# Graph attention over sorted edges: one-hots, q and columns laid out another way

## The edit

In `attend`, the turned one-hots are built by ScalarE directly from a row of local destinations that is broadcast to all partitions, the one-hots not turned by one comparison on VectorE; q is stored in two f32r parts; the columns of q and k are ordered by heads; products and weighings take more tiles at once; several semaphore waits are gone, and the buffers of one-hots and q windows are two, not three. `project` orders the weight and bias columns, splits q in two parts, and writes the rows of local destinations. The diff, cut:

```diff
+def heads_apart(ap):
+    return ap.rearrange("p (g h d) -> p g h d", h=H, d=HD)
+def heads_inside(ap):
+    return ap.rearrange("p (g d h) -> p g h d", h=H, d=HD)
+QG = [4, 4, 4, 2]
+HALVES = (range(0, 8), range(8, 14))
-    q_rows = dram("q_rows", [N + P, 3 * D], BF16)
+    q_rows = dram("q_rows", [N + P, 2 * D], F32)
+    local_rows = dram("local_rows", [BLOCKS, P * B], BF16)
...
# project, ScalarE and VectorE
-                nc.scalar.copy(q3[:, u, 0:D], qf[:, u, :]).then_inc(hi_got, 1)
-                act.wait_ge(rest_got, i + 1)
-                nc.scalar.copy(q3[:, u, D:2 * D], qf[:, u, :]).then_inc(mid_got, 1)
+                nc.scalar.copy(q2[:, u, 0:D], qf[:, u, :]).then_inc(hi_got, 1)
...
                 if two_more:
                     affine(i + 2, u)
-                dve.wait_ge(hi_got, i + 1)
-                nc.vector.tensor_tensor(qf[:, u, :], qf[:, u, :], q3[:, u, 0:D], ALU.subtract).then_inc(rest_got, 1)
                 if not (isinstance(i, int) and i == TILES - 1):
                     low_part(i + 1, 1 - u)
...
                 nc.vector.tensor_tensor(kv[:, u, :], kv_ps[u][:, :], b_kv[:, :], ALU.add).then_inc(kv_got, 1)
-                dve.wait_ge(mid_got, i + 1)
-                nc.vector.tensor_tensor(q3[:, u, 2 * D:3 * D], qf[:, u, :], q3[:, u, D:2 * D],
+                dve.wait_ge(hi_got, i + 1)
+                nc.vector.tensor_tensor(q2[:, u, D:2 * D], qf[:, u, :], q2[:, u, 0:D].bitcast(F32),
                                         ALU.subtract).then_inc(lo_got, 1)
+                if i == 8:
+                    dve.wait_ge(rows_in, 32)
+                    nc.vector.tensor_scalar(first_row[:, :], dst_rows[:, 0:1], float(N), None, ALU.min
+                                            ).then_inc(first_got, 1)
+                    dve.wait_ge(first_got, 1)
+                    nc.vector.tensor_scalar(local_row[:, :], dst_rows[:, :], first_row[:, 0:1], None, ALU.subtract
+                                            ).then_inc(rows_got, 1)
...
# attend, SyncE
+                wait(sp, oT_got, i - 1)
+                sp.dma_start(local_wide[v][:, :], local_rows[i:i + 1, :].broadcast_to([P, P * B])
+                             ).then_inc(wide_in[v], 16)
...
# attend, VectorE
-                k = kv[u][:, 2 * pair:2 * pair + 2, 0:D]
-                nc.vector.tensor_tensor(k, k, qe_ps[(PAIRS * u + pair) % 3][:, :, :], ALU.mult).then_inc(prod_got, 1)
+                k = kv[u][:, sum(QG[:g]):sum(QG[:g + 1]), 0:D]
+                nc.vector.tensor_tensor(k, k, qe_ps[g % 2][:, 0:QG[g], :], ALU.mult).then_inc(prod_got, 1)
...
-                nc.vector.tensor_reduce(score[:, :, :], kv[u][:, :, 0:D].rearrange("p t (d h) -> p h t d", h=H), AX.X,
+                nc.vector.tensor_reduce(score[:, :, :], kv[u][:, :, 0:D].rearrange("p t (h d) -> p h t d", h=H), AX.X,
                                         ALU.add).then_inc(score_got, 1)
...
+            def one_hots(i):
+                wide = [P, B, P]
+                wait(dve, agg_done, i - 1)
+                nc.vector.tensor_tensor(onehot[i % 2][:, :, :], iota_row[:, :].unsqueeze(1).broadcast_to(wide),
+                                        local[:, i, :].unsqueeze(2).broadcast_to(wide), ALU.is_equal)
...
-                for part in parts:
+                for part in HALVES:
                     v = kv[u][:, rows, D:2 * D].rearrange("p t (d h) -> p t d h", h=H)
                     nc.vector.tensor_tensor(v, v, e, ALU.mult).then_inc(ev_got, 1)
...
+            for i in range(BLOCKS + 1):
+                if i < BLOCKS:
+                    product(i, 0)
+                if i > 0:
+                    borders(i - 1)
+                if i < BLOCKS:
+                    product(i, 1)
+                if i > 0:
+                    exponents(i - 1)
+                if i < BLOCKS:
+                    product(i, 2)
+                    product(i, 3)
+                    one_hots(i)
+                if i > 0:
+                    weigh(i - 1)
+                if i > 1:
+                    carry(i - 1)
+                if i < BLOCKS:
+                    run_maxima(i)
...
# attend, ScalarE
-                for t in tiles:
-                    last = nc.scalar.activation(onehot[u][:, t, :], iota_row[:, :], ACT.Abs,
-                                                bias=rows_of[u][:, t:t + 1], scale=-1.0)
-                nc.scalar.activation(mine, mine, ACT.Relu, bias=one[:, 0:1], scale=-1.0).then_inc(onehot_got, 1)
-                    nc.scalar.copy(onehotT[:, first:first + tiles, :],
-                                   oT_ps[g % 2][:, 0:tiles, :]).then_inc(oT_got, 1)
+            def distances(i):
+                v = i % 2
+                act.wait_ge(wide_in[v], 16 * (i // 2 + 1))
+                nc.scalar.activation(local_wide[v][:, :], local_wide[v][:, :], ACT.Abs, bias=minus_row[:, 0:1],
+                                     scale=1.0).then_inc(wide_got, 1)
+            def turned(i):
+                act.wait_ge(wide_got, i + 1)
+                wait(act, qe_put, len(QG) * i)
+                nc.scalar.activation(onehotT[:, :, :], local_wide[i % 2][:, :].rearrange("n (p t) -> n t p", t=B), ACT.Relu,
+                                     bias=one[:, 0:1], scale=-1.0).then_inc(oT_got, 1)
...
# attend, TensorE
-                        last = nc.tensor.transpose(oT_ps[g % 2][:, t, :], onehot[u][:, sum(OHG[:g]) + t, :],
-                                                   ident[:, :])
-                    for t in range(2):
-                        for part in range(3):
-                            last = nc.tensor.matmul(qe_ps[(PAIRS * u + pair) % 3][:, t, :], onehotT[:, 2 * pair + t, :],
+                for t in range(QG[g]):
+                    for part in range(2):
+                        last = nc.tensor.matmul(qe_ps[g % 2][:, t, :], onehotT[:, sum(QG[:g]) + t, :],
+                                                q_win[v][:, part * D:(part + 1) * D].bitcast(F32R), start=part == 0,
+                                                stop=part == 1)
```

More of the change, by code:

```diff
@@ L222, in load_x @@
                 sp.dma_start(xt[:, u, :], x[bass.ds(row0(i), P), :]).then_inc(x_in[u], 16)
-            rounds(sp, load_x, TILES, 2)
+            for i in range(4):
+                load_x(i // 2, i % 2)
             sp.wait_ge(zeros_set, 1)
             sp.dma_start(q_rows[N:N + P, :], zeros[:, :]).then_inc(zeros_out, 16)
+            sp.wait_ge(rows_set, 1)
+            sp.dma_start(dst_rows[0:FULL, :], dst[0:FULL * P * B].rearrange("(s e) -> s e", e=P * B)
+                         ).then_inc(rows_in, 16)
+            sp.dma_start(dst_rows[FULL:BLOCKS, 0:TAIL], dst[FULL * P * B:E].rearrange("(s e) -> s e", s=1)
+                         ).then_inc(rows_in, 16)
+            for i in range(4, TILES):
+                load_x(i // 2, i % 2)
+                if i == 12:
+                    sp.wait_ge(rows_got, 1)
+                    sp.dma_start(local_rows[:, :], local_row[:, :]).then_inc(rows_out, 16)
             sp.wait_ge(zeros_out, 16)
+            sp.wait_ge(rows_out, 16)
         @block.gpsimd
@@ L285, in _ @@
             act.wait_ge(weights_in, 16 * (3 * C + 3))
-            nc.scalar.copy(w_hi[:, :, :], w_all[:, :, :]).then_inc(w_hi_got, 1)
+            for c in range(C):
+                nc.scalar.copy(heads_apart(w_hi[:, c, 0:2 * D]), heads_inside(w_all[:, c, 0:2 * D])).then_inc(w_hi_got, 1)
+                nc.scalar.copy(w_hi[:, c, 2 * D:3 * D], w_all[:, c, 2 * D:3 * D]).then_inc(w_hi_got, 1)
             normalise(0, 0)
@@ L523, in attend @@
         run_max = sb("run_max", [P, H * B])
-        list_flags = [sb(f"list_flags{u}", [H, 2 * P + 1]) for u in range(RING)]
+        list_flags = [sb(f"list_flags{u}", [H, 2 * P + 1]) for u in range(2)]
         ends_max = sb("ends_max", [H, P, 2])
-        list_fwd = sb("list_fwd", [H, RING, 2 * P])
+        list_fwd = sb("list_fwd", [H, 2, 2 * P])
         list_max = sb("list_max", [H, P, 2])
@@ L564, in attend, with store, loads @@
         block = ctx.enter_context(nc.Block())
-        GROUPS = len(OHG)
         LAST = BLOCKS - 1
[L567 to L573, removed]
+        TABLES = 6
         @block.sync
         def _(sp):
-            def store(i, j, u):
-                wait(sp, sums_got, i + 1)
-                sp.nop(nofuse=True)
[L580 to L591, removed]
+            firsts = {}
+            def store(i):
+                u = i % RING
+                sp.wait_ge(sums_got, i + 1)
+                if i > 0:
+                    sp.wait_ge(agg_out[(i - 1) % RING], 16 * ((i - 1) // RING + 1))
+                sp.nop(nofuse=True)
+                sp.dma_start(agg_rows[bass.ds(firsts.pop(i), P), :], sums[u][:, :]).then_inc(agg_out[u], 16)
+            def loads(i):
+                v = i % 2
+                wait(sp, oT_got, i - 1)
@@ L598, in body @@
[L598 to L603, removed]
+                firsts[i] = sp.value_load(base[0:1, i:i + 1], min_val=0, max_val=N)
```

(209 more changed lines are left out.)

267 lines of the change are left out of this document (88 added, 179 removed).

## The program it belongs to

```python
h = jnp.maximum(_layernorm(x, axis=-1), 0.0)
q = (h @ Wq + bq).reshape(n, HD, HEADS) * scaling     # HD = 32, HEADS = 8
k = (h @ Wk + bk).reshape(n, HD, HEADS)
v = (h @ Wv + bv).reshape(n, HD, HEADS)
s = jnp.einsum('edh,edh->eh', q[rows], k[cols])       # rows = dst, cols = src
m = jax.ops.segment_max(s, rows, num_segments=n)
e = jnp.exp(s - m[rows])
z = jax.ops.segment_sum(e, rows, num_segments=n)
out = jax.ops.segment_sum((e / z[rows])[:, None, :] * v[cols], rows, num_segments=n)
x = x + out.reshape(n, -1) @ Wo + bo
```

## Where the time went without the edit

| | |
|---|---|
| time, median of 3 | 6539.83 us (6539.77 to 6542.34) |
| profiled execution: time, span | 6540.24 us, 6538.7 us |
| busy, PE / DVE / ACT / POOL | 4732.7 / 3685.9 / 2136.7 / 3494.7 us |
| granted clock, mean | 0.842 |
| GpSimd's gathers in `attend`, 1666 | 1690.3 us busy |

### Profiler output for the unedited kernel

How to read it: one execution, slowest core, us unless ns; L and a number is a source line. 1 busy time by engine, 2 the same in 40 slices (tenths; PEclk the granted TensorE clock), 3 DMA queues, 4 the chain that set the end, 5 groups by cost and what they waited for, 6 DMA issues and landing times. The chain is left out here.

```text
span 6538.7 us, 72268 instructions
## 1 busy us (share of the span) xinstructions
PE 4732.7 (72%) x22204; PEld 3643.5 (56%) x22204; DVE 3685.9 (56%) x7463; ACT 2136.7 (33%) x5299; POOL 3494.7 (53%) x3736
## 2 busy tenths in 40 slices
PE   4664788888888888887899999994545544554554
PEld 3443556666666666665688888883434433443443
DVE  4554899999999999998444444442222222222222
ACT  2332444444444444443555555550000000000000
POOL 1222776666666666664000000006777777777776
PEclk8776888888888888888899999997777777777777
DMA  6323766666666666664444444444444444444443
GB/s 100 113 110 95 210 198 196 196 197 198 196 197 196 197 196 198 195 197 143 173 191 192 191 192 189 190 186 128 119 121 120 119 120 119 119 119 121 119 119 109
DMA packets 430887, 1043.50 MB, mean 160 GB/s; under 512 B 135537, under 2 KB 228121, under 8 KB 405417
## 3 DMA queue, kind: packets, MB, share of 16 engines
q0 software_dynamic: 237248, 726.98, 38.4%
q1 hardware_dynamic: 132464, 308.49, 12.5%
q10 hardware_dynamic: 60792, 3.40, 1.1%
HBM read 743.19 MB, written 295.32 MB: 159 GB/s over the span
## 5 line engine op out<-in xcount | busy, mean ns | idle before, releaser
L618 POOL DMA_INDIRECT kvg<-kv_rows,src_idx x1666 | 1690.3, 1015 | 759.7 <-issue 501.7
L1326 POOL DMA_INDIRECT msg_in<-msg_rows,msg_idx x1666 | 1586.3, 952 | 556.4 <-issue 507.2
L1382 PE MATMUL sum_ps_c<-msg_in,hot 128*128 128x256 f32 x3332 | 1008.0, 475 | 1051.1 <-DMA msg_in<-msg_rows,msg_idx 1051.1
L1382 PEld LDWEIGHTS sum_ps_c<-msg_in,hot 128*128 128x128 f32 x3332 | 808.5, 247 | 1250.7 <-issue 1095.4
L1344 DVE SCALAR_TENSOR_TENSOR result<-sums_c,x_in 128x256 f32<-128x256 f32 x119 | 50.7, 426 | 1595.5 <-ACT sums_c L1370 1595.5
L871 PE MATMUL qe_ps<-q_win,onehotT 128*128 128x256 bf16 x4998 | 840.1, 338 | 5.8 <-DVE kvg L640 5.8
L646 DVE TENSOR_REDUCE score<-kvg 128x112 f32<-128x3584 f32 x119 | 785.7, 6602 | 0.0
L882 PE MATMUL sum_ps<-kvg,onehot 128*128 128x264 f32 x3332 | 765.4, 388 | 3.4 <-DVE kvg L715 3.4
L1370 ACT COPY sums_c<-sum_ps_c 128x256 f32<-128x256 f32 x119 | 44.3, 372 | 2066.7 <-PE sum_ps_c L1388 2032.4
L871 PEld LDWEIGHTS qe_ps<-q_win,onehotT 128*128 128x128 bf16 x4998 | 574.0, 119 | 206.0 <-issue 40.0
L882 PEld LDWEIGHTS sum_ps<-kvg,onehot 128*128 128x128 f32 x3332 | 625.5, 191 | 106.5 <-DVE kvg L715 5.0
(11 more groups left out here) (183 smaller groups left out, 5779.2 us busy)
## 6 DMA issues: line engine op xcount, KB each, us to landing
msg_rows<-msg SPq DMA_DIRECT2D x196, 1024.0 KB, 4.1
kvg<-kv_rows,src_idx POOLq DMA_INDIRECT x1666, 4.0
msg_in<-msg_rows,msg_idx POOLq DMA_INDIRECT x1666, 2.8
kv_rows<-kv POOLq DMA_DIRECT2D x98, 256.0 KB, 2.3
q_win<-q_rows SPq DMA_DIRECT2D x119, 192.0 KB, 4.2
q_rows<-q POOLq DMA_DIRECT2D x98, 192.0 KB, 2.4
agg_rows<-sums SPq DMA_DIRECT2D x119, 132.0 KB
x_in<-x_rows SPq DMA_DIRECT2D x119, 128.0 KB, 2.3
```

The lines of the kernel that those rows point to most:

```text
L618: pool.indirect_dma_start(out=kv[u][:, t, 0:2 * D], out_offset=None, in_=kv_rows, in_offset=bass.IndirectOffsetOnAxis(ap=src_idx[:, i, t:t ...
L1326: pool.indirect_dma_start(out=msg[u][:, t, :], out_offset=None, in_=msg_rows, in_offset=bass.IndirectOffsetOnAxis(ap=msg_idx[:, i, t:t + 1 ...
L1382: last = nc.tensor.matmul(sum_ps[u][:, :], hot[u][:, t, :], msg[u][:, t, :], start=t == 0, stop=t == B - 1 and isinstance(i, int) and i == 0)
```

## On the chip

The kernel needs nearly the same time, 0.45% more.

The changed kernel takes 6571.13 us (8 runs, 6567.23 to 6575.15); the kernel before took 6541.62 us beside it. The ratio is 1.0045, with an interval of 1.0034 to 1.0056: 0.45% slower. The profiled execution has a span of 6567.5 us, 28.8 us more than before.

A forecast was written before the change was run, and what follows sets the result against it. VectorE, busy 18.7 of 20.3 us per attention block, was taken as the bound, with GpSimd's gather issue next at 18.3 us. 6,540 - 180 (attention) - 85 (projection) + 15 (costs) = 6,290 us, between 6,180 and 6,430.

The forecast's parts named there:

- a gain of 180 us in the attention stage: Attention stage: 1.5 us less per block over 119 blocks, with GpSimd's gather issue becoming the limit, 180 us.
- 70 us net in the projection: Projection: 85 us gained over 98 tiles, against about 15 us given back by broadcast lists, comparison table and larger q rows.
- GpSimd's limit: Attention: issue of 14 gathers per block, 18.3 us, taken as 18.8 because the one-hot comparison may disturb it.
- The step that priced it: Attention's score reduction on VectorE: with columns by heads, 6.60 us falls to near 3.9 us, 2.7 us less.
- VectorE's total: Attention: VectorE's work per block falls from 18.7 us to near 17.4 us, one-hots included.
- The half microsecond of waits: Attention: VectorE's waits per block, about half a microsecond beside its 17.4 us of work.
- a gain of 0.7 us on VectorE: Attention: seven products become four and four weighings become two, about 0.7 us less per block.
- The projection's gain: Projection: q's rounding wait and the subtraction leave VectorE's chain; 0.85 of 1.4 us per tile counted, 85 us.
- The 15 us of cost: Broadcast lists, the comparison's table and larger q rows give back about 15 us.
- The way to a slower kernel that was named: Attention: reduction stays near 6.6 us, VectorE needs 20.1 us per block, kernel about 6,610 us; slower given 0.08.

## Afterwards

### Why the prediction was wrong

The prediction was 6,290 us, from a gain of 180 us in the attention stage and 70 us net in the projection. The kernel takes 6,571 us and took 6,542 us before: the attention lost 200 us, the projection gained 172 us. Of the 380 us by which the attention missed its forecast, some 200 us are the new loop of waits described first below, and some 180 us are GpSimd's limit, taken too low.

**The main cause is an idle TensorE and what it does to its own order.** The prediction took it that TensorE's lost work (14 turnings of one-hots and a third of the matmuls that expand q, per block) costs nothing, and looked only at which engine is busiest. It left out the loop between engines: VectorE weighs, TensorE sums, TensorE transposes the ends of the runs, VectorE goes on. Without the turnings TensorE stands idle for some 5.5 us in front of the sums, the granted clock over the next 6.2 us is 0.55, mostly the level of 1.2 GHz, and the first 16 of the 28 passes of the sums take up to 6.6 us, not 3.8. Behind them, and behind the second half, a carry and an expansion, stand the transposes of the run ends, for which VectorE then waits 3.7 us per block. Two runs show it from two sides. With 36 passes of useless matmuls per block in the idle time the sums ran at the full clock and the kernel took 6347.4 us, 224 us less. With only the transposes put ahead of the second half of the sums, at the low clock, it took 6370.7 us, 200 us less. The page "TensorE: Matmul & The Clock Gate" of the Trainium skill, section "HAM oscillation — how this bites in real kernels", describes the same pattern: a loop whose TensorE waits between groups of matmuls begins each group at the lower clock. The traces agree: 0.55 behind the idle time of the changed kernel, 1.00 where it is filled.

**The shorter reduction also took the cover away.** The step that priced it, 6.60 us down to near 3.9, was right: it measures 3.86 us. The page "SBUF — State Buffer" of the Trainium skill, section "Door 1: The DMA port swizzle", speaks of lines of 16 bytes, each step to a new one costing extra. The old reduction's steps of eight f32 were 32 bytes apart, and that fits the two durations, though no run here varied the stride alone. But in the old kernel the second half of TensorE's sums, the carry and an expansion ran under those 6.6 us, so that TensorE was free for the transposes when the maxima came.

**VectorE's total was well priced.** Forecast were 17.4 us of work per block, measured 17.7. The half microsecond of waits forecast beside it became 4.1 us, which is the loop above.

**GpSimd's limit was mis-sized.** The prediction took 18.8 us per block for the issue of the gathers: 18.3 us read from the kernel before and 0.5 us for the comparison that builds one-hots on VectorE. Once the wait for the run ends was removed, GpSimd issued without a pause and a block took 20.5 us, as much as before the change. So even without the main cause this layout would have brought the attention stage next to nothing, and little more than the projection's 172 us would have stayed, as in those two runs. The 18.3 us left out about 0.3 us of ordinary steps between issues, which the trace books as waits for the sums. For the comparison the runs show 0.8 us (20.5 to 19.8 us per block with the one-hots back on ScalarE) and 1.0 us for weighing in two instructions and not four (19.8 to 18.8 when that was undone too, kernel time 6281.0 to 6172.6 us, which is 5.7% below the kernel before). The prediction booked larger products and fewer weighings as a gain of 0.7 us on VectorE. That gain is there (0.75 us), but the weighing's part of it, 0.3 us, costs 1.0 us on the gathers.

**The projection's gain was taken at less than half.** The prediction named the right thing: the wait for the rounding of q, and a subtraction behind it, lay ahead of the low part that TensorE needs. Of these 1.4 us per tile it counted 0.85, as TensorE would come near its own busy time. Measured are 5.25 to 3.46 us per tile, 1.8 us. TensorE's busy time is no fixed number: with fewer gaps the granted clock rose from 0.78 to 1.00, and the mean of its 512-column matmuls fell from 515-575 ns to 397-441 ns. This looks like the attention's effect with the sign turned, but that the clock gave the part beyond 1.4 us was not isolated by a run. The 15 us of cost set against the gain were not measured apart either.

**The way to a slower kernel that was named**, a reduction that stays at 6.6 us, did not come to pass: the kernel became slower by another way.

### What to carry to other kernels

Taking work off an engine that is not the limit is not free of risk: follow the loop of waits through each engine's program order, and ask what TensorE does in the gap and at what clock it comes back. Put what another engine waits for ahead of the bulk work in TensorE's order. When GpSimd issues indirect gathers, keep VectorE's instructions with two inputs from SBUF short, or elsewhere: here an issue that started during one was held until 0.8 us after its end.

### What the runs showed of the hardware that was not expected

- An issue of an indirect gather by GpSimd that starts during a VectorE comparison or weighing of two SBUF inputs ends 0.81 to 0.83 us after that instruction ends, for instructions of 1.75, 2.02 and 2.28 us alike: 2.33 us for the issue under a comparison of 1,792 elements, against 0.95 us undisturbed. An issue already under way when the comparison starts took 0.94 us.
- After 5.5 us without a matmul the granted clock over the next 6.2 us was 0.55, and 16 passes of the sums took 6.57 us. With 36 passes in that gap the clock behind it was 1.00, and the same 16 took 3.83 us.
- ScalarE's relu that reads 1,792 bf16 elements with a stride of 14 and writes f32r takes 3.52 us, the distance over the same count, read and written in order as bf16, 1.78 us. It was not on the path here.
